# Three quarters of the tower's first layer computed in parts between the units

### What does this kernel compute?

```python
def reference(dense_ctx, ids, tbl_0, ..., tbl_31, W_top1, b_top1, W_top2, b_top2, W_top3, W0, W1, W2):
    # ids [1024, 32]; tables [rows, 16]; W0 [32, 32, 64]; W1, W2 [32, 64, 64]
    e = stack([tbl_f[ids[:, f]] for f in range(32)], axis=1)        # [1024, 32, 16]
    xk, outs = e, []
    for W in (W0, W1, W2):
        xk = relu(einsum('bmd,bhd,mhk->bkd', e, xk, W))             # [1024, 64, 16]
        outs.append(sum(xk, axis=2))                                # [1024, 64]
    z = concatenate(outs, axis=1)                                   # [1024, 192]
    h = concatenate([z, dense_ctx], axis=1)                         # [1024, 208]
    h = maximum(h @ W_top1 + b_top1, 0.0)                           # [1024, 512]
    h = maximum(h @ W_top2 + b_top2, 0.0)                           # [1024, 256]
    return h @ W_top3                                               # [1024, 1]
```

### Which lines change?

The 512 columns of `z` are cut into four batches of 128. For batches 0 to 2 the tower's first layer is computed in parts, one of its four blocks of 128 outputs at a time: a part is eight matmuls (three sums of `z` and the dense features, for both groups). Eleven units, 5 to 15, each take one part, unit 14 two, on TensorE behind layer 1 of the next unit, into the PSUM tile `x0`, from which ScalarE applies ReLU into a new buffer `h_1`. The last batch's first layer stays at the end, between pieces of the second layer: the second layer of group 0 on 384 columns, the first layer of the last 128 columns, the second layer of group 1 on 384 columns, and then the second layer of the last 128 columns of both. The third layer takes the two groups alternately, into two accumulators. The first layer's weights and the dense inputs are loaded in the third unit, into buffers of their own or unused partitions of `square`. To make room the ring has 10 tiles in place of 12, the products of GpSimd 3 slots in place of 4, `relu_out` 2 buffers in place of 3, and `w_1b` lies in a slot of GpSimd's products.

```diff
-RING = 12
+RING = 10
...
 
-POOL_SLOTS = 4
-
-EARLY = 4
-AHEAD = 7
+POOL_SLOTS = 3
+
+GATHERS_3 = 4
...
+
+BATCH = COLS // 4
+EARLY_PARTS = {5: (0, (0,)), 6: (0, (1,)), 7: (0, (2,)), 8: (0, (3,)), 9: (1, (0,)), 10: (1, (1,)), 11: (1, (2,)),
+               12: (1, (3,)), 13: (2, (0,)), 14: (2, (1, 2)), 15: (2, (3,))}
+SOON = 3 * BATCH
+
+
+def early_before(u):
+
+    return sum(len(EARLY_PARTS[v][1]) for v in EARLY_PARTS if v < u)
+
+
+def batch_units(batch):
+
+    return sum(1 for u in range(UNITS) if z_at(u) < (batch + 1) * BATCH)
+
...
         prod_pool = sb("prod_pool", [P, POOL_SLOTS, N])
-        square = sb("square", [M, N])
+        square = sb("square", [P, N])
         x1_pool = sb("x1_pool", [P, N])
         x2_pool = sb("x2_pool", [P, N])
-        relu_out = [sb(f"relu_out{i}", [P, BLK]) for i in range(3)]
+
+        relu_out = [sb(f"relu_out{i}", [P, BLK]) for i in range(2)]
+        relu_out.append(relu_out[0])
...
         w_1 = sb("w_1", [P, G, K])
-        w_1b = sb("w_1b", [P, G, K])
+        w_1b = prod_pool[:, 0, 0:G * K].rearrange("p (t k) -> p t k", k=K)
...
         warm = sb("warm", [1, 1])
+        w_top1 = sb("w_top1", [P, 3, H1])
+        h_1 = sb("h_1", [P, H1 // P, 2, SOON])
+
+        w_dense = [square[64 + M * g:64 + M * g + D, 0:H1] for g in range(2)]
+        dense = [square[64 + M * g:64 + M * g + D, H1:H1 + COLS] for g in range(2)]
...
 
-        w_top1 = room(0, 3 * H1).rearrange("p (l n) -> p l n", n=H1)
-        w_dense = room(0, H1)
-        dense = room(0, BLK)
         w_top2 = room(0, H1 // P * H2).rearrange("p (s n) -> p s n", n=H2)
-        h_1 = room(1, H1 // P * 2 * BLK).rearrange("p (s g n) -> p s g n", g=2, n=BLK)
+        h_1_last = room(1, H1 // P * 2 * BATCH).rearrange("p (s g n) -> p s g n", g=2, n=BATCH)
         h_2 = room(1, H2 // P * 2 * BLK).rearrange("p (s g n) -> p s g n", g=2, n=BLK)
         y = room(1, BLK)
...
 
-        def to_h1(t, g):
-            return (x1, x0, x2)[t][:, g * BLK:(g + 1) * BLK] if t < 3 else acc[g][:, :]
+        def to_h1(i, g):
+
+            return x0[:, g * BLK + i * BATCH:g * BLK + (i + 1) * BATCH]
+
+        def to_h1_last(t, g):
+            return x2[:, g * BLK + t * BATCH:g * BLK + (t + 1) * BATCH]
 
         def to_h2(t, g):
             return (x1, x0)[g][:, t * BLK:(t + 1) * BLK]
 
         def to_y(g):
-            return x2[M * g:M * g + 1, g * BLK:(g + 1) * BLK]
+            return acc[g][M * g:M * g + 1, :]
...
                     load_first(2)
+                if u == HALVES:
+                    for g in range(2):
+                        sp.dma_start(w_top1[64 * g:64 * g + K, :, :], wt1[0:3 * K, :].rearrange("(l k) n -> k l n", k=K)).then_inc(tower_in, 16)
+                        sp.dma_start(w_dense[g], wt1[3 * K:3 * K + D, :]).then_inc(tower_in, 16)
+                        sp.dma_start(dense[g], dense_t[g]).then_inc(tower_in, 16)
 
             sp.wait_ge(prod_ready, made(3, LAST - 1))
-            for g in range(2):
-                own = slice(64 * g, 64 * g + K)
-                sp.dma_start(w_top1[own, :, :], wt1[0:3 * K, :].rearrange("(l k) n -> k l n", k=K)).then_inc(tower_in, 16)
-                own = slice(64 * g, 64 * g + D)
-                sp.dma_start(w_dense[own, :], wt1[3 * K:3 * K + D, :]).then_inc(tower_in, 16)
-                sp.dma_start(dense[own, :], dense_t[g]).then_inc(tower_in, 16)
-            sp.dma_start(w_top2[:, :, :], wt2.rearrange("(s p) n -> p s n", p=P)).then_inc(tower_in, 16)
+            sp.dma_start(w_top2[:, :, :], wt2.rearrange("(s p) n -> p s n", p=P)).then_inc(w_top2_in, 16)
             for g in range(2):
...
 
+            def buffer_free(u, layer):
+
+                if layer == 0 and u > 1:
+                    act.wait_ge(summed[2], u - 1)
+                if layer == 2:
+                    act.wait_ge(summed[0], min(u + 2, UNITS))
+
             def sum_kept(u, layer, src):
 
+                buffer_free(u, layer)
                 if u:
                     act.wait_ge(summed[layer], u)
...
 
+            def early_h1(u):
+
+                batch, parts_of = EARLY_PARTS.get(u, (0, ()))
+                if parts_of:
+                    act.wait_ge(h1_soon_mm, early_before(u) + len(parts_of))
+                for i, t in enumerate(parts_of):
+                    for g in range(2):
+                        last = nc.scalar.activation(h_1[:, t, g, batch * BATCH:(batch + 1) * BATCH], to_h1(i, g), ACT.Relu,
+                                                    bias=b_1[:, t:t + 1])
+                    last.then_inc(h1_soon_out, 1)
+
+            def early_h1_kept(u):
+                if early_before(u):
+                    act.wait_ge(h1_soon_out, early_before(u))
+
             def base_tile(u):
                 act.wait_ge(first_in, 16 * (u + 1))
+                early_h1_kept(u - 1)
                 if u:
                     act.wait_ge(prod_ready, made(1, u - 1))
                 nc.scalar.activation(x0[:, 0:width(u)], first[:, 0:width(u)], ACT.Copy).then_inc(x0_ready, 1)
...
                 act.wait_ge(prod_free, used(2, u))
+                if u == LAST:
+                    early_h1_kept(u)
                 spread_out(u, x2_of(u), src).then_inc(x_ready[1], 1)
...
             act.wait_ge(consts_in, 48)
             nc.scalar.activation(warm[:, :], w_sq[0:1, 0:1], ACT.Relu)
+            act.wait_ge(small_in, 48)
...
                 after_2(u)
                 after_1(u + 1)
+                early_h1(u)
                 sum_2(u)
...
 
-            act.wait_ge(small_in, 48)
-            for t in range(H1 // P):
-                for g in range(2):
-                    act.wait_ge(h1_mm, 2 * t + g + 1)
-                    nc.scalar.activation(h_1[:, t, g, :], to_h1(t, g), ACT.Relu, bias=b_1[:, t:t + 1]).then_inc(h1_out, 1)
+
+            for g in range(2):
+                act.wait_ge(h1_mm, 2 * (H1 // P - 1) + g + 1)
+                for t in range(H1 // P):
+                    nc.scalar.activation(h_1_last[:, t, g, :], to_h1_last(t, g), ACT.Relu, bias=b_1[:, t:t + 1]).then_inc(h1_out, 1)
...
-                contract(u, to, w_sq[:, :], square[:, :], False, True).then_inc(square_free, 1)
+                contract(u, to, w_sq[:, :], square[0:M, :], False, True).then_inc(square_free, 1)
...
 
+            def sums_in(to, t, l, columns):
+                for g in range(2):
+                    own = slice(64 * g, 64 * g + K)
+                    last = nc.tensor.matmul(to(g), w_top1[own, l, t * P:(t + 1) * P], z[own, l, columns],
+                                            start=l == 0, stop=l == 2)
+                return last
+
+            def dense_in(to, t, columns):
+                for g in range(2):
+                    nc.tensor.matmul(to(g), w_dense[g][:, t * P:(t + 1) * P], dense[g][:, columns], start=False, stop=False)
+
+            def early_h1(u):
+                batch, parts_of = EARLY_PARTS.get(u, (0, ()))
+                columns = slice(batch * BATCH, (batch + 1) * BATCH)
+                if parts_of:
+                    pe.wait_ge(tower_in, 96)
+                if early_before(u):
+                    pe.wait_ge(h1_soon_out, early_before(u))
+                for i, t in enumerate(parts_of):
+                    for l in range(2):
+                        pe.wait_ge(summed[l], batch_units(batch))
+                        sums_in(lambda g: to_h1(i, g), t, l, columns)
+                    dense_in(lambda g: to_h1(i, g), t, columns)
+                    pe.wait_ge(summed[2], batch_units(batch))
+                    sums_in(lambda g: to_h1(i, g), t, 2, columns).then_inc(h1_soon_mm, 1)
...
             for u in range(LAST):
                 layer(u, 2, order_of(2, u))
                 layer_1(u + 1)
+                early_h1(u)
                 if u + 1 < LAST:
                     layer(u, 3, order_of(3, u))
...
 
-            def sums_in(t, l):
-                for g in range(2):
-                    own = slice(64 * g, 64 * g + K)
-                    last = nc.tensor.matmul(to_h1(t, g), w_top1[own, l, t * P:(t + 1) * P], z[own, l, :],
-                                            start=l == 0, stop=l == 2)
-                    if l == 2:
-                        last.then_inc(h1_mm, 1)
-
-            def dense_in(t):
-                for g in range(2):
-                    own = slice(64 * g, 64 * g + D)
-                    nc.tensor.matmul(to_h1(t, g), w_dense[own, t * P:(t + 1) * P], dense[own, :], start=False, stop=False)
-
-            pe.wait_ge(tower_in, 112)
+            def to_layer_2(g, t, columns, h, done):
+                for s in range(H1 // P):
+                    if done:
+                        pe.wait_ge(h1_out, g * (H1 // P) + s + 1)
+                    last = nc.tensor.matmul(to_h2(t, g)[:, columns], w_top2[:, s, t * P:(t + 1) * P], h[:, s, g, :],
+                                            start=s == 0, stop=s == H1 // P - 1)
+                if done:
+                    last.then_inc(h2_mm, 1)
+
```

(60 more changed lines are left out.)

### Where does the old version spend its time?

How to read it: one execution, slowest core, us unless ns; L and a number is a source line. 1 busy time by engine, 2 the same in 40 slices (tenths; PEclk the granted TensorE clock), 3 DMA queues, 4 the chain that set the end, 5 groups by cost and what they waited for, 6 DMA issues and landing times.

```text
span 626.2 us, 9918 instructions
## 1 busy us (share of the span) xinstructions
PE 573.1 (92%) x2620; PEld 193.7 (31%) x2620; DVE 547.3 (87%) x298; ACT 467.3 (75%) x3337; POOL 457.8 (73%) x353
## 2 busy tenths in 40 slices
PE   0389879999999998999999999999998999999998
PEld 0144322323232333333232323323343333233332
DVE  0389997999999999999999999999998999999500
ACT  0146677979797969689797969696978959796521
POOL 6777887889896988888888979798788866174000
PEclk9999889999999998999999999999898999999999
DMA  4878795939495776949394949587593939363100
GB/s 98 248 224 303 288 408 183 416 123 412 149 392 205 300 280 235 363 161 415 118 416 127 411 173 360 222 310 288 198 397 102 416 124 421 134 270 66 28 0 0
DMA packets 39187, 153.17 MB, mean 245 GB/s; under 512 B 8493, under 2 KB 18585, under 8 KB 23771
## 3 DMA queue, kind: packets, MB, share of 16 engines
q1 hardware_dynamic: 23956, 144.33, 58.7%
q0 software_dynamic: 8192, 2.11, 3.3%
q10 hardware_dynamic: 6983, 6.11, 3.0%
HBM read 147.60 MB, written 4.92 MB: 244 GB/s over the span
## 4 chain that ended last, share of the span: by engine, by line
POOL 31%; PE 25%; issue 16%; DVE 13%; ACT 3%; DMA 2%; POOLq 0%; SPq 0%; DVEq 0%
PE acc L638 20%; POOL rows L398 18%; POOL prod_pool L411 12%; DVE prod L448 12%; PE x L729 2%; ACT x L504 2%; PE x L698 1%; DMA spread<-x_scratch 1%; ACT relu_out L516 1%; DMA rows<-table,ids_sb 1%; PE x L720 1%; PE x L706 1%; PE acc L698 0%; ACT x_pool L504 0%; PE acc L706 0%
## 5 line engine op out<-in xcount | busy, mean ns | idle before, releaser
L448 DVE TENSOR_TENSOR prod<-spread,x 128x2048 f32<-128x2048 f32 (+2 forms) x277 | 536.7, 2006 | 17.3 <-DMA spread<-x_scratch_half 7.1
L638 PE MATMUL acc<-prod,w 128*64 128x512 f32 (+1 forms) x2076 | 460.2, 580 | 49.5 <-DVE prod L448 38.6
L398 POOL DMA_INDIRECT rows<-table,ids_sb x256 | 242.7, 948 | 81.2 <-issue 76.8
L638 PEld LDWEIGHTS acc<-prod,w 128*64 128x64 f32 x2076 | 151.2, 140 | 341.7 <-issue 251.9
L411 POOL TENSOR_TENSOR prod_pool<-spread,x_pool 128x1024 f32<-128x1024 f32 (+1 forms) x93 | 214.9, 2346 | 40.6 <-ACT x_pool L504 40.1
L516 ACT ACTIVATE relu_out<-acc 128x16 f32<-128x16 f32 x960 | 161.1, 359 | 8.2 <-DVE xt L437 5.4
L516 ACT ACTIVATION_READ_ACCUMULATOR relu_out<-acc 128x1 f32 x960 | 161.6, 385 | 0.0
L504 ACT ACTIVATE x<-acc 64x512 f32<-64x512 f32 (+1 forms) x136 | 74.1, 545 | 89.4 <-PE acc L638 87.7
L523 ACT ACTIVATE relu_out<-relu_out 128x16 f32<-128x16 f32 x544 | 110.4, 388 | 0.0
L523 ACT ACTIVATION_READ_ACCUMULATOR relu_out<-relu_out 128x1 f32 x544 | 110.1, 374 | 0.0
L638 PE MATMUL acc<-prod_pool,w 128*64 128x512 f32 (+1 forms) x372 | 94.7, 586 | 0.3 <-POOL prod_pool L411 0.3
(11 more groups left out here) (25 smaller groups left out, 33.6 us busy)
## 6 DMA issues: line engine op xcount, KB each, us to landing
spread<-x_scratch SPq DMA_DIRECT2D x120, 1024.0 KB, 8.8
first<-x_scratch SPq DMA_DIRECT2D x15, 512.0 KB, 7.7
spread<-x_scratch_half SPq DMA_DIRECT2D x14, 512.0 KB, 7.1
rows<-table,ids_sb POOLq DMA_INDIRECT x256
x_scratch<-xt ACTq DMA_DIRECT2D x15, 256.0 KB
w<-w ACTq DMA_DIRECT2D x2, 512.0 KB, 4.8
spread<-x_scratch_half SPq DMA_DIRECT2D x4, 256.0 KB, 4.6
spread<-wt SPq DMA_DIRECT2D x2, 384.0 KB, 4.5
```

Source lines behind the costliest of these rows:

```text
L398: nc.gpsimd.indirect_dma_start(rows[u % 2][:, j * D:(j + 1) * D], None, table, bass.IndirectOffsetOnAxis(ap=index, axis=0)).then_inc(gathe ...
L448: nc.vector.tensor_tensor(prod[:, at:at + count, 0:n], tiles(u, t, count), x[:, 0:n].rearrange("p (a n) -> p a n", a=1).to_broadcast([P, c ...
L638: last = nc.tensor.matmul(parts(to[K * blk:K * blk + K, 0:n]), w, side(moving[:, 0:2 * n], blk), start=start, stop=stop)
```

### How fast was the old version?

| What | Before |
|---|---|
| Median of 3 runs | 629.24 us |
| The profiled execution's own time | 628.08 us |
| Its span | 626.2 us |
| TensorE busy | 573.1 us, 92% of the span |
| VectorE busy | 547.3 us, 87% |
| ScalarE busy | 467.3 us, 75% |
| GpSimd busy | 457.8 us, 73% |
| Mean granted TensorE clock | 0.986 |

### What did the forecast say?

It took TensorE and VectorE to bound the units and TensorE alone the tail: 629.2 + 8 for the parts - 9.6 in the tail = 627.6 us, taken as 626 for possibly better-hidden parts, range 616 to 637.

### What happened to the run time?

The edit saved 1.4% of the run time.

The changed kernel took 620.34 us (median of 4 runs, 619.51 to 622.29) against 629.18 us (4 runs): a ratio of 0.9859, 95% interval 0.9832 to 0.9887, or 8.8 us less. The forecast was 626 us in 616 to 637, so 3.2 us less, with a chance of 0.52 for a gain at all.

What follows compares the result with a forecast made beforehand.

Steps and rivals of the forecast that it cites:

- plus 8 for the parts: In the units: moved first-layer parts need about 20 us of TensorE against some 12 of slack over eleven units, plus 8.
- minus 9.6 in the tail: After the units, TensorE alone: the tail takes 25.2 us against 34.8 before, by moving most of the first layer out.
- What bounds the units: From 300 to 400 us: TensorE busy 97.67 and VectorE 99.74 of 100 us, both nearly full.
- the room a unit has: TensorE in each unit: lasts about 33.5 us, its 148 instructions need 32.35, so slack is about 1.1 us.
- The cost of a short product: Moved parts on TensorE: a pair at 128 columns takes 0.22 + 0.18 = 0.40 us, a part 1.6 to 1.7.
- The rival in which 0.30 us of weight loads is laid bare at each pair: Parts cost 2.1 to 2.4 us, units grow 1.1 each, tail gives only 6: 636 us; no separate chance given.
- The smaller buffers: Ring of 10 and three GpSimd slots should not bind, as VectorE needs to be only some four tiles ahead.
- The early load: First-layer weights loaded early, where the DMA engines are busy 0.73: may cost up to 1 us.

### Why the gain was larger than forecast

**The main cause.** The kernel became 8.8 us faster because the tail, which is TensorE's alone, lost 12.2 us (36.67 to 24.51), and the work that left it went into room that TensorE had in the units at no cost. With all parts left out and everything else of the change kept, the kernel took 620.75 us, the changed kernel 620.34. Between 12.2 and 8.8 stand 4.6 us lost ahead of the parts and 1.0 us by which the units came out shorter in the two profiles.

**The number and the range.** The forecast's sum was 627.6 us: 629.2, plus 8 for the parts, minus 9.6 in the tail. Measured were -1.0 for the parts, -12.2 in the tail and +4.6 at the start, a term that the sum did not have. The time lies inside 616 to 637 because the range was wide enough for an error of 9 us in one term and because the loss at the start gave back half of it; that much was luck. A gain had been given hardly more than an even chance, 0.52.

**What bounds the units.** The forecast said that TensorE and VectorE are both nearly full there. It is GpSimd that paces them in the kernel before: sixteen gathers at 1.25 us and six products at 2.35 us come to about 34 us a unit (the same product comes again after 33.85 us), and two long gaps of GpSimd, 1.96 and 3.09 us in ten rounds, bring the mean to the 34.3 us of a unit. In 309 us it waited for other engines for 0.6 us. With fourteen gathers in place of sixteen the kernel before took 619.69 us in place of 628.62, its units 33.56 us. The forecast was nearly right on VectorE, which needs 33.5 us a unit and sets the pace as soon as GpSimd does not; it was wrong on TensorE. The page of the profile hid GpSimd's part, since it shows that engine busy 73% (some 85% from 100 to 500 us): 0.30 us of each gather's 1.25 is issue and not counted. The line of the page that gives it away is the idle time of the gathers, 81.2 us, nearly all put down to issue and not to another engine.

The Trainium skill, "Perfetto Trace Analysis", section "DMA Instruction — SWDGE (GPSIMD)", says that the profiled end of such a DMA is when GpSimd's processors have written the last descriptor, not when the data have moved. This case's traces agree: in the changed kernel the last gather for unit 5 ended at 132.30 us, and VectorE's transposition of that unit's rows waited for them until 136.67. The skill's "GPSIMD Engine Reference", section "3.1 Elementwise — side-by-side cycle accounting", gives about 2.6 cycles per element for an elementwise operation on two tensors at 1.2 GHz; for 1,024 elements that is an estimate of 2.2 us, and this trace has 2.35.

**The step that failed: the room a unit has.** The forecast took the length of a unit as 33.5 us from 442 instructions in the best 100 us, and TensorE's need as 32.35 us, so a room of 1.1 us, and charged 8 us for the parts. Both figures were off. The length is 34.3 us when it is taken from mark to mark over ten units (343.18 us); the counts of two other stretches of 100 us, 424 and 430, had said as much. The need is 32.05 us, measured where TensorE is 100% busy; the 32.35, from one group of 56, was 1% high. The room is 2.2 us, a part takes 1.49, and the cost is not 8 us but none (342.21 against 343.18 us for ten units).

Busy time would have misled here too: TensorE was shown busy 331.88 of 343.18 us in the ten units before, which leaves 11.3 us, and the eleven parts put into them take 16 us. Its 148 instructions a unit are shown busy for 33.2 us where 32.05 are enough.

Nor does the lack of a cost hang on GpSimd alone. At VectorE's 33.56 us a unit the room is 1.5 us and a part takes 1.49. With fourteen gathers a unit, where GpSimd does not hold the units, the parts added 3.25 us to the ten units, 1.3 of them where two parts stand in one unit. With TensorE's need and the part put right and the unit left at 33.5 us, the forecast's own sum would have charged some 2 us in place of 8 (twelve parts of 1.49 against eleven times 1.45); the longer unit takes away the rest.

**The edge of that room.** With every part made twice the kernel took 627.5 us, 7.2 more, and TensorE set the pace at 34.83 us a unit. So beside a mean unit of 34.3 us one part fits with some 0.7 us to spare and a second does not; beside a unit at VectorE's pace one part fits with nothing to spare.

**The cost of a short product.** The forecast had 0.40 us for a pair at 128 columns, made of 0.22 streaming and 0.18 exposed loading. It is 0.42 for a pair on its own, but four instructions of a run of eight or twelve take less (12 in 0.87 us), so a part took 1.49 us in place of 1.6 to 1.7. The rival in which 0.30 us of weight loads is laid bare at each pair (2.1 to 2.4 us a part, 636 us) did not happen.

**The tail.** Forecast 9.6 us less, measured 12.2. The first layer's last quarter took 5.35 us (forecast 6.5) and the second layer's 3.6 us (4.3); the third layer, side by side, took 1.86 (1.8). What follows the third layer took 3.0 us, where 2 stood for ReLU and copies. In all the tail took 24.5 us in place of the 25.2 forecast, and the tail before was 36.67 us up to the end of the span where the forecast had set 34.8; these two make up the 2.6 us.

**The smaller buffers.** Said not to bind, and nothing showed that they do: on the kernel before, ring 10 and three slots gave 630.4 us, ratio 1.0007 (0.9984 to 1.0029).

**The early load.** Said to cost up to 1 us, and left out of the sum. Together with the small buffers on the kernel before it gave 631.92 us, ratio 1.0029 (1.0006 to 1.0051), and the unit behind the load lasted 36.37 us in place of 33.56, VectorE waiting 2.6 us for gathered rows. The changed kernel has the same long unit (36.35 us). That is 2.8 of the 4.6 us lost at the start. The spread tiles queued behind the weights kept the DMA engines full from 130 to 135 us (busy 1.03 against 0.24 without the load), just when the last rows for the next unit were gathered; that this held the rows up is read from the trace, and no run moved the load to try it. Of the rest 1.5 us stand ahead of unit 2, whose mark lies between 69.7 and 74.9 us in the eight profiles, so that a pair of profiles can't tell a cost from chance there. The changed kernel also has waits that neither test kernel has, one of ScalarE for the small constants ahead of the first unit among them; its first mark is not later for it (26.04 us against 26.24).

### What carries over to other kernels?

An engine's busy share is not its load: add the issue gaps between its instructions, and compare the distance of the same instruction from one round of the loop to the next with the sum of what each engine has to do in it. Room for more work is read over many rounds, from mark to mark, and not from the best stretch; work moved from a tail into that room is free up to an edge, past which it costs. Leaving the moved work out altogether is the cheapest test of whether it costs anything, and once the engine that paced the loop is relieved, the same work is no longer free.

### What did the runs show that was not expected?

TensorE's granted clock falls after waits of its own, and the parts prevented that. In the kernel before three of the ten units had one wait of TensorE of 1.3 to 1.9 us, and in these the mean granted clock was 0.95 of the upper level, 2.4 GHz, and TensorE's busy time rose by some 0.8 us. A unit without such a wait and one with it:

```profile
201.84:235.69 33.85, 33.07 (x150) 10.06 (x149) 31.94 (x17) 28.81 (x212) 29.26 (x22) 1.00 0.73 277
440.58:475.70 35.12, 33.83 (x150) 12.88 (x148) 33.36 (x18) 28.36 (x211) 29.31 (x23) 0.95 0.71 267
```

In the changed kernel two units of the ten have the same late gathers, but TensorE's single waits there are 0.2 us at most and the clock stays at 1.00:

```profile
240.00:275.14 35.14, 34.63 (x167) 11.38 (x165) 34.99 (x19) 29.81 (x215) 30.23 (x24) 1.00 0.70 269
478.62:513.81 35.19, 34.66 (x166) 11.38 (x164) 34.94 (x19) 29.81 (x215) 28.08 (x21) 1.00 0.68 267
```

With the parts left out and the rest of the change kept, three units have such waits again (1.3 to 1.7 us) and a clock of 0.95. The units of the changed kernel are no shorter for it (35.14 and 35.19 us against 35.12), so the fuller clock gave nothing here: the late rows set their length.
